# Fourth layer norm of a graph network: relu of centred rows on VectorE, inverse deviation on a scaled adjacency copy

**Trace summary.** One profiled execution on the slowest core, in us unless ns is written; L12 is line 12 of the kernel. 1 busy time (PEld: TensorE's weight loads), 2 busy tenths in 40 slices (PEclk: granted clock), 3 DMA queues, 4 the chain that ended last, 5 costly groups with the idle time before them and its releaser, 6 DMA issues.

```text
span 90.8 us, 2287 instructions; the slowest of 8 cores (88.8 to 90.8 us)
## 1 busy us (share of the span) xinstructions
PE 84.2 (93%) x792; PEld 76.7 (84%) x792; DVE 69.2 (76%) x208; ACT 65.6 (72%) x177; POOL 52.7 (58%) x122
## 2 busy tenths in 40 slices
PE   5988599999999998999999999999999999999950
PEld 5988598978888976999998897989999989999920
DVE  0245899999998999999999999899985136533550
ACT  6013375689999999878799999999986865645310
POOL 3240700994958988877797787897950799100000
PEclk9999999999999999999999999999999999999999
DMA  1999999920000000000000000000000000003343
GB/s 49 96 286 291 289 284 250 295 74 0 4 7 0 4 7 0 4 0 7 0 0 0 0 0 0 11 0 0 0 0 0 0 4 0 7 0 116 108 136 102
DMA packets 6155, 5.52 MB, mean 61 GB/s; under 512 B 640, under 2 KB 5376, under 8 KB 6144
## 3 DMA queue, kind: packets, MB, share of 16 engines
q1 hardware_dynamic: 6144, 5.38, 21.7%
HBM read 4.33 MB, written 1.05 MB: 59 GB/s over the span
## 4 chain that ended last, share of the span: by engine, by line
PE 55%; DVE 27%; DMA 7%; POOL 4%; issue 3%; SPq 1%; DVEq 0%; POOLq 0%
PE bank L765 29%; PE score_ps L765 21%; DMA x_in<-x 7%; DVE hT_r_lo L653 4%; DVE xn L639 4%; DVE x_res L694 3%; DVE scores_sb L668 3%; DVE u L688 3%; DVE x_res L678 2%; PE bank L816 2%; DVE x_out L747 1%; PE bank L900 1%; PE bank L866 1%; DVE probs L703 1%; DVE stats L611 1%
## 5 line engine op out<-in xcount | busy, mean ns | idle before, releaser
L392 POOL TENSOR_TENSOR rstd<-rstd,minus_half 128x1 f32<-128x1 f32 x16 | 9.5, 596 | 1.3
L668 DVE TENSOR_TENSOR scores_sb<-score_ps,adjT 128x1024 f32<-128x1024 f32 x8 | 9.5, 1212 | 0.0
L519 ACT ACTIVATE scores_sb<-scores_sb 128x1024 f32<-128x1024 f32 x8 | 8.5, 1074 | 0.3 <-DVE scores_sb L668 0.3
L765 PE MATMUL score_ps<-zeros 128*128 128x128 f32 x36 | 7.1, 364 | 1.0 <-POOL zeros L351 1.0
L765 PEld LDWEIGHTS score_ps<-zeros 128*128 128x128 f32 x36 | 6.6, 276 | 1.0 <-POOL zeros L351 1.0
L485 ACT ACTIVATE squared<-xn 128x256 f32<-128x256 f32 x16 | 6.6, 416 | 0.6 <-DVE xn L639 0.6
L606 DVE BATCH_NORM_STATS2 stats<-x_in 128x6 f32<-128x256 f32 x8 | 3.2, 416 | 4.1 <-DMA x_in<-x 4.1
L444 POOL TENSOR_TENSOR x_res<-x_res,b_sb 128x256 f32<-128x256 f32 x8 | 6.2, 809 | 0.0
L639 DVE TENSOR_SCALAR xn<-x_res,sums 128x256 f32<-128x256 f32 x16 | 5.8, 379 | 0.1
L630 DVE TENSOR_SCALAR xn<-x_in,meanvar,rstd 128x256 f32<-128x256 f32 x8 | 4.1, 547 | 2.2 <-POOL rstd L375 2.0
L560 ACT ACTIVATE hT<-bank,columns_sb 128x256 f32<-128x256 f32 x8 | 3.7, 468 | 2.2 <-PE bank L765 2.1
(11 more groups left out here) (181 smaller groups left out, 339.3 us busy)
## 6 DMA issues: line engine op xcount, KB each, us to landing
out_x<-x_out SPq DMA_DIRECT2D x8, 128.0 KB, 2.4
x_in<-x SPq DMA_DIRECT2D x3, 256.0 KB, 6.2
W_sb<-w_conv SPq DMA_DIRECT2D x3, 256.0 KB, 6.2
adjT<-adj_t SPq DMA_DIRECT2D x4, 128.0 KB, 6.0
adj_in<-adj SPq DMA_DIRECT2D x4, 128.0 KB, 5.3
x_in<-x SPq DMA_DIRECT2D x2, 128.0 KB, 2.8
Wp_sb<-w_heads SPq DMA_DIRECT2D x1, 256.0 KB, 5.1
Wg_sb<-w_gcn SPq DMA_DIRECT2D x1, 256.0 KB, 4.3
```

What stands on the lines that cost most here:

```text
L392: nc.gpsimd.tensor_tensor(inv_std, inv_std, minus_half[:, 0:1], ALU.pow).then_inc(s_rstd[l], 1)
L519: nc.scalar.activation(t, t, ACT.Tanh).then_inc(s_tanh[i], 1)
L668: nc.vector.tensor_tensor(scores_sb[s % SCORE_BUFFERS][:, part(i, HALF), :].rearrange("p r (c n) -> p (r c) n", n=PN), score_ps[:, part(i, ...
L765: return nc.tensor.matmul(o, lhsT, rhs, start=start, stop=stop)
```

**Starting point.**

| | us |
|---|---|
| time, median of 3 runs (lowest, highest) | 92.89 (92.28, 93.08) |
| the profiled execution: its own time | 92.66 |
| its span (slowest of 8 cores, 88.8 to 90.8) | 90.8 |
| TensorE busy | 84.2 |
| VectorE busy | 69.2 |
| ScalarE busy | 65.6 |
| GpSimd busy | 52.7 |

**Computes.**

```python
h = jnp.maximum(_layernorm(x, axis=-1), 0.0)
x = x + _L3_gnn_ref(h, adj, W1, b1, W2, b2, W3, b3)

def _layernorm(x, axis=-1, eps=1e-05):
    m = jnp.mean(x, axis=axis, keepdims=True)
    v = jnp.var(x, axis=axis, keepdims=True)
    return (x - m) / jnp.sqrt(v + eps)

def _gcn_layer(x, adj, W, b):                      # W1 and W2 with a relu behind, W3 without
    support = jnp.einsum('bnf,fh->bnh', x, W)
    return jnp.einsum('bnm,bmh->bnh', adj, support) + b
```

**Patch.** The relu of the fourth norm is taken of the centred rows, and the inverse deviation, which is positive, is multiplied into the rows of a copy of the transposed adjacency, of which the matmul `ah` makes use. Both steps are on VectorE. The step of ScalarE and the two operations per graph on `shift` on GpSimd, with their waits, are gone. GpSimd computes each weight remainder in two pieces, each with a place of its own in the order. All numbers of `START` are new, so the orders of every engine differ.

```diff
 START = dict(        # every entry has new numbers; those with a new shape, and some of the rest:
-    gcn_lo=(15.84,),
+    gcn_lo=(21.31, 19.19),
-    att_lo=(21.18,),
+    att_lo=(23.36, 31.8),
-    conv1_w_lo=(29.69,),
+    conv1_w_lo=(35.98, 26.87),
-    conv2_w_lo=(43.03,),
+    conv2_w_lo=(42.51, 38.53),
-    conv3_w_lo=(25.81,),
+    conv3_w_lo=(54.92, 22.75),
...
-    scale3=(45.99, 49.52, 56.43, 52.9, 58.77, 67.26, 61.87, 60.29),
-    normalise3=(47.16, 50.66, 57.73, 55.98, 60.05, 68.4, 63.64, 61.72),
-    residual2_bias=(68.35, 71.95, 69.72, 57.61, 73.09, 71.08, 69.03, 70.4),
-    ah=(49.5, 51.39, 58.56, 56.62, 61.72, 69.12, 64.44, 62.37),
+    scale3=(47.4, 50.78, 57.68, 55.61, 60.79, 68.19, 63.76, 62.42),
+    normalise3=(47.29, 51.0, 59.15, 56.84, 60.95, 68.14, 64.73, 62.8),
+    residual2_bias=(70.79, 61.28, 69.43, 68.74, 70.11, 73.48, 71.48, 72.35),
+    ah=(50.54, 51.97, 60.14, 58.25, 63.54, 70.29, 65.47, 64.2),
...
-    conv3=(70.42, 76.29, 76.41, 76.84, 82.79, 82.15, 80.08, 82.03),
-    residual3=(77.45, 77.11, 80.76, 80.42, 83.72, 83.29, 81.1, 82.86),
+    conv3=(77.78, 80.98, 82.9, 79.88, 84.81, 84.17, 81.42, 84.05),
+    residual3=(82.91, 82.13, 83.72, 83.25, 85.76, 85.32, 82.57, 84.88),
+    scale_rows=(49.81, 51.66, 59.85, 57.85, 62.31, 68.82, 64.97, 63.36),
...
             def remainder(key, w, halves_of_w):
-                def step():
+                def step(k):
                     hi, lo = halves_of_w
                     pool.wait_ge(s_w_hi[key], 1)
-                    nc.gpsimd.tensor_tensor(lo[:], w[:], hi[:].bitcast(f32), ALU.subtract).then_inc(s_w_lo[key], 1)
+                    nc.gpsimd.tensor_tensor(lo[:, k, :], w[:, k, :], hi[:, k, :].bitcast(f32),
+                                            ALU.subtract).then_inc(s_w_lo[key], 1)
...
             def scale3(q):
-                inv_std, offset = rstd[s][:, g:g + 1], shift[s][:, g:g + 1]
+                inv_std = rstd[s][:, g:g + 1]
                 pool.wait_ge(s_var[3], nth("variance3", q))
                 nc.gpsimd.tensor_tensor(inv_std, meanvar[s][:, g, 1:2], eps[:, 0:1], ALU.add).then_inc(s_veps[3], 1)
-                nc.gpsimd.tensor_tensor(offset, meanvar[s][:, g, 0:1], minus_one[:, 0:1], ALU.mult).then_inc(s_negmean, 1)
                 pool.wait_ge(s_veps[3], nth("scale3", q))
                 nc.gpsimd.tensor_tensor(inv_std, inv_std, minus_half[:, 0:1], ALU.pow).then_inc(s_rstd[3], 1)
-                pool.wait_ge(s_negmean, nth("scale3", q))
-                pool.wait_ge(s_rstd[3], nth("scale3", q))
-                nc.gpsimd.tensor_tensor(offset, offset, inv_std, ALU.mult).then_inc(s_shift, 1)
...
-            def normalise3(q):                     # on ScalarE
-                s, g = divmod(q, PAIR)
-                act.wait_ge(s_shift, nth("scale3", q))
-                nc.scalar.activation(xn[s][:, g, :], x_res[s][:, g, :], ACT.Relu, bias=shift[s][:, g:g + 1],
-                                     scale=rstd[s][:, g:g + 1]).then_inc(s_norm[3], 1)
...
+            def normalise3(q):                     # on VectorE
+                s, g = divmod(q, PAIR)
+                dve.wait_ge(s_var[3], nth("variance3", q))
+                nc.vector.tensor_scalar(xn[s][:, g, :], x_res[s][:, g, :], meanvar[s][:, g, 0:1], 0.0,
+                                        ALU.subtract, ALU.max).then_inc(s_norm[3], 1)
+
+            def scale_rows(q):
+                s, g = divmod(q, PAIR)
+                dve.wait_ge(s_rstd[3], nth("scale3", q))
+                nc.vector.tensor_scalar(adjT_scaled[s][:, g, :], adjT[s][:, g, :], rstd[s][:, g:g + 1], None,
+                                        ALU.mult).then_inc(s_adjT_scaled, 1)
...
             def conv1_graph(q):
                 pe.wait_ge(s_norm[3], nth("normalise3", q))
+                pe.wait_ge(s_adjT_scaled, nth("scale_rows", q))
                 for f in range(KC):
-                    last = by_graphT(bank_of(q)[:, part(f, N)], q, f, flat(xn[q // PAIR]))
+                    last = by_graphT(bank_of(q)[:, part(f, N)], q, f, flat(xn[q // PAIR]), adjT_scaled)
```

More of the change, by code:

```diff
@@ L6 @@
 START = dict(
[L7 to L10, removed]
-    gcn_lo=(15.84,),
-    att_cols=(18.28,),
-    att_hi=(20.42,),
-    att_lo=(21.18,),
-    conv1_w_hi=(21.46,),
-    conv1_w_lo=(29.69,),
-    conv2_w_hi=(39.28,),
-    conv2_w_lo=(43.03,),
-    conv3_w_hi=(25.1,),
-    conv3_w_lo=(25.81,),
-    bias_less_one=(23.26,),
-    stats0=(2.7, 4.59, 7.69, 7.38, 8.32, 8.63, 12.24, 11.36),
-    variance0=(3.15, 5.04, 8.14, 8.23, 8.94, 9.09, 14.65, 14.04),
@@ L24 @@
[L24 to L80, removed]
@@ L81 @@
-    stats3=(45.29, 48.81, 55.05, 51.72, 57.57, 66.37, 61.12, 59.41),
-    variance3=(45.74, 49.26, 55.84, 52.65, 58.28, 67.0, 61.58, 60.04),
-    scale3=(45.99, 49.52, 56.43, 52.9, 58.77, 67.26, 61.87, 60.29),
-    normalise3=(47.16, 50.66, 57.73, 55.98, 60.05, 68.4, 63.64, 61.72),
-    residual2_bias=(68.35, 71.95, 69.72, 57.61, 73.09, 71.08, 69.03, 70.4),
-    ah=(49.5, 51.39, 58.56, 56.62, 61.72, 69.12, 64.44, 62.37),
-    ah_out=(51.15, 52.16, 59.31, 58.23, 65.45, 70.19, 65.19, 63.34),
-    ah_lo=(52.34, 52.74, 59.73, 59.1, 66.69, 70.61, 65.61, 64.35),
@@ L89 @@
[L89 to L99, removed]
@@ L100 @@
-    support3_out=(65.72, 66.87, 74.32, 75.64, 82.35, 81.64, 79.64, 80.5),
-    conv3=(70.42, 76.29, 76.41, 76.84, 82.79, 82.15, 80.08, 82.03),
-    residual3=(77.45, 77.11, 80.76, 80.42, 83.72, 83.29, 81.1, 82.86),
-    store=(177.45, 177.11, 180.76, 180.42, 183.72, 183.29, 181.1, 182.86),
+    keep_warm=(6.05, 7.93, 9.79, 12.57),
+    heads_hi=(6.31,),
+    heads_lo=(10.5,),
+    gcn_hi=(17.87,),
+    gcn_lo=(21.31, 19.19),
+    att_cols=(19.16,),
+    att_hi=(21.47,),
+    att_lo=(23.36, 31.8),
@@ new lines @@
+    conv1_w_hi=(26.12,),
+    conv1_w_lo=(35.98, 26.87),
+    conv2_w_hi=(37.44,),
+    conv2_w_lo=(42.51, 38.53),
+    conv3_w_hi=(22.04,),
+    conv3_w_lo=(54.92, 22.75),
+    bias_less_one=(25.38,),
+    stats0=(3.13, 4.78, 8.16, 7.62, 9.02, 9.33, 12.11, 11.8),
+    variance0=(3.58, 5.4, 8.61, 8.07, 9.64, 9.78, 12.62, 14.12),
+    scale0=(3.84, 5.66),
+    normalise0=(5.09, 6.52, 9.87, 10.18, 11.18, 11.49, 16.1, 17.06),
+    scale0p=(None, 8.87, 10.04, 14.38),
+    transpose0g=(5.55, 6.98),
@@ new lines @@
+    relu0g=(6.03, 7.47),
+    project0g=(7.15, 8.58),
+    project_out=(10.38, 17.16, 18.39, 25.41),
+    transform=(11.26, 18.29, 19.27, 26.61),
+    transform_out=(12.44, 19.57, 21.0, 27.9),
+    to_nodes=(14.43, 22.19, 29.49, 30.03),
+    nodes_out=(15.28, 23.04, 30.53, 31.01),
+    scores=(13.45, 20.24, 24.61, 28.56),
+    mask_scores0=(14.97, 21.57, 27.18, 31.03),
+    tanh0=(16.22, 23.52, 28.64, 32.94),
+    mask_scores1=(18.03, 22.7, 26.05, 29.9),
+    tanh1=(20.05, 24.47, 29.59, 31.48),
@@ new lines @@
+    attend=(21.16, 25.59, 31.18, 34.05),
+    attend_out=(22.56, 26.92, 32.47, 35.29),
+    back=(24.16, 27.81, 33.12, 36.47),
+    residual0=(24.99, 25.33, 28.63, 29.56, 35.12, 33.95, 37.75, 38.09),
+    degrees=(16.74, 17.7, 17.38, 16.41),
+    lap_a=(20.05, 18.19, 32.41, 28.95),
+    adj_mask=(12.42, 33.01, 35.84, 32.55),
+    lap_b=(21.92, 24.67, 29.95, 23.97),
+    lap_c=(31.23, 27.48, 33.47, 30.66),
+    transpose0=(None, 11.8, 12.9, 17.84),
+    relu0=(None, 12.92, 13.76, 19.1),
+    relu0_lo=(None, 13.55, 14.39, 21.0),
@@ new lines @@
+    project=(None, 14.97, 16.4, 22.73),
+    normalise1=(25.67, 28.97, 32.75, 33.21, 35.58, 34.86, 41.15, 39.63),
+    square1=(27.4, 34.42, 37.04, 38.34, 38.74, 41.91, 42.31, 40.61),
+    scale1=(28.05, 35.0, 37.63, 39.14, 40.1, 43.17, 48.8, 44.08),
+    transpose1=(27.26, 32.3, 33.57, 33.79, 36.23, 35.3, 44.5, 40.61),
+    relu1=(28.38, 33.89, 34.15, 36.43, 36.78, 39.14, 47.04, 41.65),
+    relu1_lo=(29.23, 34.53, 36.04, 37.08, 37.42, 39.89, 47.53, 42.61),
+    gcn=(30.47, 35.53, 37.74, 38.77, 39.78, 44.94, 49.23, 43.31),
@@ new lines @@
+    gcn_out=(32.16, 36.69, 39.24, 40.22, 41.4, 46.17, 50.61, 45.39),
+    laplacian=(32.69, 37.62, 40.49, 41.16, 42.31, 47.37, 51.2, 46.37),
+    residual1=(33.51, 38.45, 41.86, 42.94, 43.33, 49.36, 52.52, 47.86),
+    normalise2=(34.29, 38.96, 42.38, 43.72, 43.96, 50.28, 53.35, 48.79),
+    square2=(36.03, 39.4, 45.24, 44.08, 47.31, 51.44, 55.82, 50.01),
+    scale2=(36.62, 41.0, 46.5, 45.05, 47.89, 54.02, 56.77, 51.33),
+    transpose2=(34.98, 39.61, 44.28, 44.11, 44.72, 51.42, 53.73, 50.07),
@@ new lines @@
+    relu2=(35.77, 40.1, 45.9, 44.59, 45.64, 52.61, 55.56, 50.65),
+    relu2_lo=(36.37, 40.61, 46.56, 45.07, 46.97, 53.58, 56.2, 51.81),
+    wh=(36.91, 41.27, 48.51, 45.65, 47.47, 54.13, 56.67, 52.3),
+    wh_out=(37.98, 42.71, 49.65, 46.69, 49.29, 57.28, 57.67, 53.44),
+    spread=(39.49, 43.24, 50.24, 47.22, 49.95, 57.81, 58.2, 53.97),
+    z_out=(40.36, 43.77, 50.92, 47.97, 50.41, 59.65, 58.54, 54.33),
+    logits=(40.94, 44.53, 51.45, 48.58, 51.24, 60.33, 58.94, 54.85),
+    exp=(41.26, 44.85, 51.84, 48.91, 52.23, 60.73, 59.27, 55.18),
@@ new lines @@
```

(66 more changed lines are left out.)

**Effect.** The kernel now needs 1.0% more time.

The changed kernel takes 93.72 us (median of 4 runs, 93.38 to 93.84) against 92.77 us before on the same chip: ratio 1.010, 95% interval 1.0056 to 1.0145. On another chip it was timed again, 93.67 against 92.25 us, ratio 1.013 (1.007 to 1.019). The change makes the kernel slower by about 1%.

The account below looks back on a forecast made before the run. VectorE, then GpSimd's small steps, were taken to bound the kernel up to 54.99 us, and TensorE from there to the end. 92.9 + 1.0 - 0.45 - 0.3 gave about 93.2 us, between 91.3 and 95.0.

Parts of the forecast that it names:

- VectorE and ScalarE are both full where the change acts: From 50 to 55 us VectorE is busy for 4.96 and ScalarE for 4.98 us; from 60 to 65, 4.84 and 4.88.
- The row pass was put at 170 ns: VectorE's new pass over half as many elements, estimated at half of a 345 ns centring pass.
- The added sum: Over eight graphs, centring and the half-size pass put 4.1 us more on VectorE; ScalarE loses 4.8 us.
- Only two graphs' worth of passes: Of VectorE's added work only what lies ahead of the hand-over to TensorE counts: 1.0 us slower.
- TensorE's work from 55 us on sets the end: TensorE holds the chain without a gap from 54.99 us, and its own work is unchanged.
- The credit of 0.45 us for GpSimd's shift steps: Two shift operations leave the chain, 0.14 and 0.19 us with about 0.1 us of waits: 0.45 us faster.
- The credit of 0.3 us for the lighter ScalarE: ScalarE serves TensorE's banks sooner, put at half of one 600 ns pass: 0.3 us faster.
- The halved remainders: The weights' remainders in halves lie beside the chain; no term in the sum.
- All orders change: Every order changes with the edit; called the larger uncertainty, with no size in the sum.
- The stores lie closer together: At the kernel's end the last convolutions and stores lie closer together; no size given.

**Why the time came out 1% slower.**

The main cause is that the change adds work to VectorE while VectorE is the engine on the path. With the row pass taken out of the changed kernel it takes 92.84 instead of 93.67 us, beside 92.25 before, so this pass, with VectorE's wait for the inverse deviation ahead of it, is 0.8 of 1.4 us. With the new norm alone, in the orders of before, the kernel takes 95.04 against 92.12 us; VectorE then holds the chain that ended last from 44 to 68.5 us, and the norm's passes in it add up to 2.7 us. In the change as a whole about half of this is hidden: with the new norm and the new orders, but whole remainders, the kernel takes 94.59 us, and with the halved remainders 93.7 us.

Point by point:

- VectorE and ScalarE are both full where the change acts, and VectorE gets more work: right. It gained 2.8 us of centring and 2.7 us of row scaling, and ScalarE's relu of 4.8 us went. The durations overlap with those of their neighbours: the busy time of VectorE over the whole kernel rose by 2.3 us only, that of ScalarE fell by 3.8.
- The row pass was put at 170 ns, half of the centring pass: wrong as a duration. It took 342 ns on the mean (280 the median, one of 754) beside 346 for twice the elements. In the chain a pass takes 0.18 to 0.20 us, mostly, since the next instruction starts before it ends, so as occupation of the engine the estimate was near. The added sum was 5.5 us of durations and not 4.1.
- Only two graphs' worth of passes, 1.0 us, was to count, as TensorE takes over the chain at 55 us: this is the step that failed. For the row passes it gave 0.34 us, and leaving them out, with VectorE's wait ahead of them, gave back 0.8. The chain of the changed kernel has only three pieces of the new passes, 0.72 us, so the count looks right in it; but the chain is no price list, and the hand-over isn't fixed. It moved to 58.7 us in the changed kernel and to 68.7 us under the orders of before, where the chain has passes of nearly all graphs, 2.7 us. What VectorE is given behind a hand-over has to fit into its slack there, and from 60 to 65 us that was 0.16 of 5 us in the kernel before.
- That TensorE's work from 55 us on sets the end, since it is unchanged: half right. In the changed kernel the hand-over came 3.7 us later and the last matmul only 0.74 us, as the order gave TensorE more to do before it (582 matmuls instead of 557).
- The credit of 0.45 us for GpSimd's shift steps: it did not come. The steps are gone from the chain, but the power step that stays took 0.90 us in it instead of 0.51, so that GpSimd's stretch there is 1.17 us long and was 1.18. On the mean the power step took 734 ns, before 588. With the old norm under the new orders it took 547, and with the row pass left out 719, so the row pass isn't what slows it; what does was not tried.
- The credit of 0.3 us for the lighter ScalarE: no run isolates it. When ScalarE was given the row scaling, the kernel took 93.91 us, no less than the whole change.
- The halved remainders were put at nothing, as lying beside the chain: wrong. GpSimd computes two of them while VectorE's instructions in the chain take 0.89 us instead of 0.34 and 0.76 instead of 0.29, 1.0 us of waiting beside remainders, of which the chain of the kernel before has none (it has one wait of 0.4 us beside another step of GpSimd). With whole remainders at the same places these took 1.43 and 1.30 us, and the changed kernel 94.59 us.
- All orders change, and this was called the larger uncertainty: right in kind. With the halving they took back 1.4 us of what the new norm costs, more than either credit: from 95.04 us, with the new norm in the orders of before, to 94.59 by the new orders with whole remainders, and from there to 93.7 by the halving.
- The stores lie closer together: seen, with eight issues in 3.5 us instead of 6.7, each landing in 2.8 instead of 2.4 us, and 0.4 us more from the last addition to the end. That this costs time was not tested by a run.

The forecast of 93.2 us lay 0.5 us below the time, in the right direction, as a debit that was too small met credits that didn't come and a regain by the orders that it hadn't counted. That the number is so near is in part luck.

What stays open: how the other 0.6 us of the changed kernel divide between the centring pass, the last stores and the orders, and how much of the 1.0 us that VectorE waits beside the remainders would come back if they stood elsewhere.

**What to carry to other kernels.**

A pass moved between two full engines has to be priced over the whole stretch in which its new engine has no slack, and not only up to the place where the old chain leaves it, because the hand-over can move. Test a reordering together with the change it was made for, and the change under the old orders too: here the orders with the halved remainders were worth 1.4 us with the new norm, and cost 3.7 us with the old one. If VectorE is on the path, cut a long GpSimd instruction with tensors in SBUF into pieces, and look at which instructions of VectorE it runs beside: those reading PSUM were not delayed here (0.48 and 0.42 us beside a remainder of 1.43 us).

**What the runs showed of the hardware.**

- An instruction of VectorE with two inputs in SBUF (`probs` and `mask`, 128x128) took 0.29 us with GpSimd idle, 0.76 us beside a remainder of 0.73 us on GpSimd and 1.30 us beside one of 1.29 us, and ended 0.15 us behind GpSimd both times, as if it had stood still until then. This bears out the Trainium skill, SBUF — State Buffer, section "Who interferes with whom": VectorE and GpSimd share a pair of ports under an exclusive lock, and an instruction of VectorE with two inputs in SBUF contends with one of GpSimd that reads SBUF. The traces here agree.
- A `tensor_scalar` of VectorE from SBUF to SBUF (`xn`, 128x256) waited in the same way: 0.89 us beside a remainder of 0.73 us and 1.43 us beside one of 1.27 us, about 0.34 us elsewhere. Two instructions that read PSUM (`u` and `hT_r_lo`, 128x256) took 0.48 and 0.42 us beside a remainder of 1.43 us, no more than elsewhere.
- Half the elements did not halve a pass: 280 ns (median) for 128x128 and 343 ns for 128x256 with `tensor_scalar` in fp32. The Trainium skill, VectorE: DVE Perf Modes, section on the TRN2 errata, tells of a fixed extra latency per instruction with its source in SBUF; that agrees with these two durations.
